# Attention scores of a vision layer: 64x64 TensorE tiles with keys spread over four images instead of eight

## The diff under test

The spread keys hold four images side by side instead of eight. Partitions 0 to 63 hold images 0 to 3, partitions 64 to 127 hold images 4 to 7, and both halves use the same columns. Each of the four score matmuls of a quarter becomes two, over 64 rows and 144 columns, one for each half of the partitions (`r`). The halves write to different banks, and the two values of `m` lie side by side in a bank, so the maximum and its subtraction read the scores in another order. The tile `kept_for_the_next_stage` only takes up space.

```diff
@@ -46,12 +46,13 @@
 M_BLK = M_ID + P
 M_LOW = M_BLK + TT
 M_IOTA = M_LOW + TT
-M_M8 = M_IOTA + TS
-M_A3 = M_M8 + 8
+M_M4 = M_IOTA + TS
+M_A3 = M_M4 + 4
 M_END = M_A3 + 3
 AB = 8
 AU = B // AB
 AI = HEADS // 2
+RB = AB // 2
 AQ = AI // 2
 ROWS = 64 + N
 CST = 2 * 16
@@ -66,7 +67,7 @@
     m[:TT, M_LOW:M_LOW + TT] = m[:TT, M_BLK:M_BLK + TT] * (t[:, None] <= t[None, :])
     s = np.arange(TS)
     m[:TT, M_IOTA:M_IOTA + TS] = np.where(s[None, :] // CAP == t[:, None] // N, s[None, :] % CAP + 1, -1)
-    m[:, M_M8:M_M8 + AB] = np.arange(P)[:, None] // HD == np.arange(AB)[None, :]
+    m[:, M_M4:M_M4 + RB] = np.arange(P)[:, None] // HD % RB == np.arange(RB)[None, :]
     m[:TT, M_A3:M_A3 + 3] = (t[:, None] // N) == np.arange(3)[None, :]
     return m
 
@@ -180,7 +181,7 @@
         kst = [sb(stage, f"kst{k}", [P, HEADS, N]) for k in range(2)]
         vb = [sb(stage, f"vb{k}", [TT, 3, HEADS, 3, HD + 1]) for k in range(2)]
         Qc = [sb(stage, f"Qc{k}", [P, HEADS * N]) for k in range(2)]
-        Kbd0 = sb(stage, "Kbd0", [P, HEADS, AB, N])
+        Kbd0 = sb(stage, "Kbd0", [P, HEADS, RB, N])
         Kc = [sb(stage, f"Kc{k}", [P, HEADS * N]) for k in range(2)]
         SC, PT, PV = bank_pair, bank[6:8], bank[4:6]
         s_q_in = [sem("qk_in0"), sem("qk_in1")]
@@ -222,11 +223,11 @@
 
         def block_keys(Kbd, par, quarters=range(4)):
 
-            mask = mk[:, M_M8:M_M8 + AB].unsqueeze(1).unsqueeze(3).to_broadcast([P, 4, AB, N])
+            mask = mk[:, M_M4:M_M4 + RB].unsqueeze(1).unsqueeze(3).to_broadcast([P, 4, RB, N])
             kg = Kc[par][:].rearrange("p (g k) -> p g k", k=N)
             for q in quarters:
                 nc.gpsimd.tensor_tensor(Kbd[:, 4 * q:4 * q + 4], mask,
-                                        kg[:, 4 * q:4 * q + 4, :].unsqueeze(2).to_broadcast([P, 4, AB, N]),
+                                        kg[:, 4 * q:4 * q + 4, :].unsqueeze(2).to_broadcast([P, 4, RB, N]),
                                         ALU.mult).then_inc(s_Kbd, 1)
 
         def load_contexts(sp, i):
@@ -568,8 +569,9 @@
 
         def attend():
             ctx = ExitStack()
-            Kbd = [Kbd0, sb(ctx, "Kbd1", [P, HEADS, AB, N])]
-            mx = [sb(ctx, f"mx{k}", [ROWS, 2, AB]) for k in range(2)]
+            Kbd = [Kbd0, sb(ctx, "Kbd1", [P, HEADS, RB, N])]
+            sb(ctx, "kept_for_the_next_stage", [P, HEADS, AB, N])
+            mx = [sb(ctx, f"mx{k}", [ROWS, 2, 2, RB]) for k in range(2)]
             pr = [sb(ctx, f"probs{k}", [ROWS, 2, AB, N]) for k in range(2)]
             pT = [sb(ctx, f"probsT{k}", [TT, 2, 3 * ROWS]) for k in range(2)]
             rc = [sb(ctx, f"rc{k}", [ROWS, 2, AB]) for k in range(2)]
@@ -622,7 +624,7 @@
 
             def vector(dve):
                 def scores_of(b):
-                    return SC[b][0:ROWS].rearrange("p m (s k) -> p m s k", k=N)
+                    return SC[b][0:ROWS].rearrange("p r (m s k) -> p r m s k", m=2, k=N)
 
                 def find_max(i, par, q):
                     n, b = i * AQ + q, q % 2
@@ -635,8 +637,8 @@
                     dve.wait_ge(s_red, n + 1)
                     if not (isinstance(n, int) and n < 2):
                         dve.wait_ge(s_T, n - 1)
-                    top_of = mx[b][:].unsqueeze(3).to_broadcast([ROWS, 2, AB, N])
-                    nc.vector.tensor_tensor(pr[b][:], scores_of(b), top_of,
+                    top_of = mx[b][:].unsqueeze(4).to_broadcast([ROWS, 2, 2, RB, N])
+                    nc.vector.tensor_tensor(pr[b][:].rearrange("p m (r s) k -> p r m s k", r=2), scores_of(b), top_of,
                                             ALU.subtract).then_inc(s_sub, 1)
 
                 def values_of(b):
@@ -722,10 +724,13 @@
                     if not (isinstance(n, int) and n < 2):
                         pe.wait_ge(s_sub, n - 1)
                     for m in range(2):
-                        for h in range(2):
-                            g = 4 * q + 2 * m + h
-                            last = nc.tensor.matmul(SC[b][64 * h:64 * h + N, m], Qc[par][:, g * N:(g + 1) * N],
-                                                    Kbd[par][:, g].rearrange("p s k -> p (s k)"), start=True, stop=True)
+                        for r in range(2):
+                            for h in range(2):
+                                g = 4 * q + 2 * m + h
+                                last = nc.tensor.matmul(SC[b][64 * h:64 * h + N, r, m * RB * N:(m + 1) * RB * N],
+                                                        Qc[par][64 * r:64 * r + 64, g * N:(g + 1) * N],
+                                                        Kbd[par][64 * r:64 * r + 64, g].rearrange("p s k -> p (s k)"),
+                                                        start=True, stop=True)
                     last.then_inc(s_S, 1)
 
                 def turn(i, par, q):
```

## What the kernel has to compute

```python
Q = Q.reshape(B * H, S, D)      # B = 64 images, H = 16, S = 36, D = 16
scores = jnp.einsum('bqd,bkd->bqk', Q, K) / jnp.sqrt(jnp.float32(D))
attn = jax.nn.softmax(scores, axis=-1)
ctx = jnp.einsum('bqk,bkd->bqd', attn, V)
```

## Where the time went without the edit

| | value |
|---|---|
| median of 3 runs | 567.83 us (564.0 to 569.88) |
| the profiled execution, its own time | 573.66 us |
| its span in the profile | 571.9 us |
| mean granted TensorE clock | 0.952 |
| busy: PE, DVE, ACT, POOL | 90%, 69%, 44%, 42% |
| L727, scores, as the trace has it | 256 matmuls of 288 columns, 146.9 to 229.2 us |
| L228, keys spread, | 32 operations, 67.8 us busy, 2150 ns each |

### Profiler output for the unedited kernel

One profiled execution on the slowest core, in us unless ns is written; L12 is line 12 of the kernel. 1 busy time (PEld: TensorE's weight loads), 2 busy tenths in 40 slices (PEclk: granted clock), 3 DMA queues, 4 the chain that ended last, 5 costly groups with the idle time before them and its releaser, 6 DMA issues.

```text
span 571.9 us, 12207 instructions
## 1 busy us (share of the span) xinstructions
PE 514.0 (90%) x4366; PEld 461.5 (81%) x4366; DVE 396.7 (69%) x943; ACT 252.3 (44%) x544; POOL 242.7 (42%) x209
## 2 busy tenths in 40 slices
PE   2679999997789979869978999999999999999896
PEld 2579899897546645648867899999999999999775
DVE  1678888787558857549985685959577685956343
ACT  1324453452448756325535763634435263633232
POOL 3024323325689965012234645464544445461000
PEclk9779999999889989969968999999999999999999
DMA  5606866748958676963001252222223222200054
GB/s 174 180 20 107 128 114 128 131 80 108 140 111 105 96 117 69 98 146 129 17 1 57 78 185 75 76 73 73 73 75 116 102 73 73 73 0 1 23 146 117
DMA packets 138854, 52.73 MB, mean 92 GB/s; under 512 B 111544, under 2 KB 133308, under 8 KB 138812
## 3 DMA queue, kind: packets, MB, share of 16 engines
q1 hardware_dynamic: 138812, 52.17, 43.2%
HBM read 38.01 MB, written 14.14 MB: 91 GB/s over the span
## 4 chain that ended last, share of the span: by engine, by line
PE 54%; SPq 15%; DVE 14%; DMA 9%; issue 4%; ACT 3%; DVEq 0%; ACTq 0%
PE bank L1350 18%; PE bank L1337 16%; DMA xraw<-in_x 5%; SPq L206 5%; PE bank L1489 3%; PE bank L1236 3%; PE bank L410 3%; SPq L262 2%; SPq L199 2%; SPq L299 2%; DVE pT_lo L483 2%; DMA cN<-c_scratch 2%; PE bank L398 2%; PE bank L1476 1%; DVE hb L985 1%
## 5 line engine op out<-in xcount | busy, mean ns | idle before, releaser
L1350 PE MATMUL bank<-hidden_lo,w_hi 128*128 128x324 f32 (+1 forms) x256 | 76.8, 300 | 0.0
L1337 PE MATMUL bank<-xin_hi,w_hi 128*128 128x324 f32 (+1 forms) x256 | 76.0, 297 | 0.3 <-ACT hidden L1375 0.2
L1350 PE MATMUL bank<-hidden_hi,w_lo 128*128 128x324 f32 (+1 forms) x256 | 76.2, 298 | 0.0
L1350 PE MATMUL bank<-hidden_hi,w_hi 128*128 128x324 f32 (+1 forms) x256 | 76.1, 297 | 0.0
L1337 PE MATMUL bank<-xin_hi,w_lo 128*128 128x324 f32 (+1 forms) x256 | 75.7, 296 | 0.0
L1337 PE MATMUL bank<-xin_lo,w_hi 128*128 128x324 f32 (+1 forms) x256 | 75.5, 295 | 0.0
L228 POOL TENSOR_TENSOR Kbd<-mk,Kc 128x1152 f32<-128x1152 f32 x32 | 67.8, 2150 | 18.1 <-ACT Kc L680 16.1
L1424 DVE TENSOR_TENSOR hidden_lo<-hidden,hidden_hi 128x252 fp32r<-128x252 f32 (+1 forms) x128 | 73.7, 576 | 0.0
L1390 POOL TENSOR_TENSOR w_lo<-w2s,w_hi 128x256 fp32r<-128x256 f32 x64 | 55.2, 877 | 43.0 <-ACT w_hi L1371 42.9
L1375 ACT ACTIVATE hidden<-bank 128x252 f32<-128x252 f32 (+1 forms) x128 | 52.7, 412 | 43.0 <-DVE hidden_lo L1424 23.3
L1384 POOL TENSOR_TENSOR w_lo<-w1s,w_hi 128x512 fp32r<-128x512 f32 x28 | 45.0, 1635 | 48.4 <-ACT w_hi L1362 48.4
(11 more groups left out here) (153 smaller groups left out, 1292.1 us busy)
## 6 DMA issues: line engine op xcount, KB each, us to landing
w1s<-in_L_ffn_w SPq DMA_DIRECT2D x8, 1024.0 KB, 4.9
w2s<-in_L_ffn_w SPq DMA_DIRECT2D x8, 1024.0 KB, 5.5
xraw<-in_x SPq DMA_DIRECT2D x30, 216.0 KB
v_scratch<-vs SPq DMA_DIRECT2D x11, 216.0 KB
q_scratch<-qs SPq DMA_DIRECT2D x22, 108.0 KB, 4.6
k_scratch<-ks SPq DMA_DIRECT2D x22, 108.0 KB, 6.1
cN<-c_scratch SPq DMA_DIRECT2D x11, 216.0 KB
qst<-q_scratch SPq DMA_DIRECT2D x8, 288.0 KB, 4.9
```

Of the source, the lines that this page charges most:

```text
L1337: last = nc.tensor.matmul(bank[i % 4][:, 0:HS[n]], w1p[a][:, k, m * P:(m + 1) * P], xp[b][:, k, OFF[n]:OFF[n] + HS[n]], start=(k == 0 and ...
L1350: last = nc.tensor.matmul(bank[4 + 2 * n + f][:, 0:HS[n]], w2p[a][:, m, f * P:(f + 1) * P], hp[b][:, m, OFF[n]:OFF[n] + HS[n]], start=(m = ...
```

## Measured

Change in run time: +0.97%.

The changed kernel took 575.69 us in the median (573.51 to 585.15, 5 runs) against 568.44 us before (564.0 to 572.96, 5 runs). The ratio is 1.0097, with a 95% interval of 1.0054 to 1.014: slower by about 1%. Some executions of a kernel run over 1.5% longer than its fastest; the ratios in this document leave them out, and the profiled execution after is one of them. So this trace shows more of what follows than the three executions behind the ratio, whose mean clocks were 0.934 to 0.943; the run with TensorE's half of the change alone, further down, shows the same in an execution of 573.79 us.

What follows compares the result with a forecast made beforehand. The SyncE queue's transfers were taken to bound most of the attention stage, so only its earlier start counted: 1.1 us, about 1 us and some tenths, summed to 2.3; 567.8 - 2.3 = 565.5 us, range 560.5 to 569.5.

Steps and rivals of the forecast that it cites:

- A steady quarter: In the attention stage's steady stretch, halved scores save some 0.55 us per quarter, taking it from 2.26 to perhaps 2.1 us.
- GpSimd's four operations: GpSimd's work per unit in the attention stage, spreading the keys, should fall from 8.40 to about 4.2 us.
- The second unit: At the attention stage's start, its scores come 1.1 us forward, about another 1 us and some tenths follow: 2.3 us earlier.
- For 60 us the SyncE queue was to set the end: Attention stage, 168.54 to 228.31 us: the queue's transfers stay the same, so a faster TensorE only waits.
- A lower clock after more waits: TensorE's clock falls after more gaps: six restarts at 1 us each, carried onward, about 572 us; slower by over 1%: 0.1.

## Review

### Why the prediction was wrong

The forecast was 565.5 us, a little faster (range 560.5 to 569.5), and the kernel became slower by 1% (575.69 us).

**The main cause.** With the scores in tiles of 64 rows and 144 columns, TensorE mostly does not get back to 2.4 GHz soon after a wait. In a run with that half of the change alone (574.03 us, ratio 1.011) it waited 4.07 us, and then ran eight quarters (four heads of eight images each, four of them a unit), from 155 to 183 us, at 1.2 GHz while it was busy without a gap; a quarter takes 3.37 us there and 2.06 us at 2.4 GHz, and through this whole stretch the chain of waits runs over TensorE. In the kernel before, after a wait of the same 4.07 us, the clock was back after about 5 us. That this passes through the clock, and not through the tiles as such, is shown by issuing half of the score matmuls a second time: TensorE had more to do, the clock came back within about 6 us of each fall, its mean was 0.964 instead of 0.940, and the ratio to the kernel before 1.0012 instead of 1.0122. That it takes the tiles is shown by scores just as short over all 128 rows, half as many matmuls: clock 0.952, ratio 1.0015. The two ratios near 1 were measured on another chip than the two losses of 1%, each against the kernel before on its own chip. The Trainium skill's page "TensorE: Matmul & The Clock Gate" (Part 1) says that the slow clock is the default state, and that activity releases it. The traces agree on a lower level (0.50) after waits; in the run with TensorE's half alone it stood beside 10.00 of 10 us busy, which that sentence leaves unexplained.

**What the steps were worth.**

- A steady quarter was to go from 2.26 to perhaps 2.1 us: right at the full clock, where it took 2.06 us, sometimes 2.27.
- GpSimd's four operations were to fall from 8.40 to about 4.2 us a unit: right, 4.53 us.
- The second unit was to start earlier, and all behind it by 2.3 us: over-sized. With GpSimd's half alone the first unit handed over only 0.6 us earlier (21.0 us after its start instead of 21.6), and the time was the same (ratio 1.0003). Halving GpSimd's share exposed the next thing in the row: the scores then waited 3.10 us, until ScalarE had copied the queries, and ScalarE waited 2.28 us for the keys of the third unit, against 1.92 us before.
- For 60 us the SyncE queue was to set the end, with TensorE faster than its supply: this is the step that failed. It holds at 2.4 GHz. Before, the queue began the loads of values at 168.5, 178.6 and 189.8 us, 10 to 11 us apart. At 1.2 GHz a unit takes 4 x 3.37 = 13.5 us, TensorE becomes the slower of the two, and after the change these loads were 13.3 us apart at first (164.84 to 178.12), and 13.5 us with TensorE's half alone (165.73 to 179.19).
- A lower clock after more waits, at 1 us for each of six restarts, about 572 us, was named as the strongest way to the other side and given little chance: the right mechanism, but priced from how soon the clock came back in the kernel before, and therefore far too cheap. The trace before showed the price of a restart for its own matmuls, not for those that the change brings: eight quarters at 3.37 instead of 2.06 us are, as an estimate, 10 us of TensorE's time after one wait, part of which it would otherwise have spent waiting for the queue.

**Where the saved work went.** Even with the clock up nothing was gained: the runs with short scores over 128 rows and with half the scores twice were level with before (1.0015 and 1.0012). In the chain of waits of the first of these, the SyncE queue's transfers lead from 173 to 212 us, and ScalarE's copies and exponentials take much of what follows; in the second the queue leads from 164 to 198 us. TensorE's share was not what most of those stages waited for.

**What stays open.** Which property of the tiles keeps the clock low, their half height, the four of them side by side, their double number or the changes of tiling, was not tried apart. Nor does the low clock follow every wait: in the changed kernel it lasted once only 6 us, after a wait of 1.84 us. Issuing all scores twice brought the clock back too (0.964) but ran at a ratio of 1.0125, so a clock that is back does not by itself bring the time back. There a quarter takes 2.40 us at full clock instead of 2.26, and the chain of waits runs over TensorE from 152 to 196 us; that accounts for part of the loss, 2.6 us of stage in its trace, and the rest is not shown.

### What to carry to other kernels

Before shortening the matmuls of a stage in which TensorE often waits, ask what its clock does after each wait, and price every duration of that stage at 1.2 GHz too: here the whole quarter went from 2.06 to 3.37 us, the untouched transposes included. Saving work on an engine that already waits for a queue can gain nothing and can still cost the clock. When a change halves one of several things that end at nearly the same time, look for the next one behind it before counting the half as gained.

### What the runs showed of the hardware

- TensorE can be counted busy without a gap and stay at 1.2 GHz for long: with TensorE's half of the change alone, from 155 to 183 us after a wait of 4.07 us, and again from 208 to 228 us. In the kernel before and the two runs with scores over all 128 rows the low stretches of this stage lasted 3 to 7 us.
- Going from the value products to the scores costs more with tiles of 64 rows: at full clock the scores started 0.63 us after the values did (181.24 to 181.87), and 0.52 us in the kernel before (185.78 to 186.30) and in the run with scores of 144 columns over all 128 rows (172.22 to 172.74). The Trainium skill's page "TensorEngine Tiling (Array Packing)" (Key Properties) says that changing the tiling mode drains TensorE; this 0.11 us a quarter agrees with it, though no run tells a drain from the other costs of the smaller tiles, and at 32 quarters is an estimate of 3.5 us on TensorE.
